# Routed items' rows turned on the way in and by VectorE, and GpSimd's row transfers kept to three in flight

**Trace summary.** The page is one execution under the profiler, slowest core; times in us unless marked ns, Lnnn a source line. Parts: engine busy times, 40 slices in busy tenths (PEclk is TensorE's granted clock), DMA queues, the critical chain, the costliest instruction groups (busy, mean ns, idle before and its releaser), DMA issues.

```text
span 2183.9 us, 44148 instructions
## 1 busy us (share of the span) xinstructions
PE 1991.9 (91%) x11870; PEld 1395.1 (64%) x11870; DVE 1419.2 (65%) x3810; ACT 1226.2 (56%) x3036; POOL 1454.2 (67%) x2052
## 2 busy tenths in 40 slices
PE   5888999899885999999999999999999499999995
PEld 4444544544334777777777776777777377777774
DVE  4767788787875776444675787647775164666656
ACT  2565676676754565555566565645656255555542
POOL 1434455454662888888730887888778588858757
PEclk8797898899986999999999999999999799999998
DMA  4296678655606545666654666536656356767633
GB/s 114 37 242 132 194 213 192 157 121 95 119 11 174 178 154 196 203 202 198 190 165 146 192 201 198 182 121 186 196 179 203 112 183 197 223 213 212 194 94 100
DMA packets 262467, 361.47 MB, mean 166 GB/s; under 512 B 51552, under 2 KB 226976, under 8 KB 261536
## 3 DMA queue, kind: packets, MB, share of 16 engines
q1 hardware_dynamic: 224608, 256.35, 41.8%
q0 software_dynamic: 36864, 100.71, 14.4%
q10 hardware_dynamic: 768, 1.57, 0.5%
HBM read 209.34 MB, written 180.22 MB: 178 GB/s over the span
## 4 chain that ended last, share of the span: by engine, by line
PE 53%; POOL 7%; DVE 4%; issue 3%; ACT 1%; DMA 1%; DVEq 0%; SPq 0%; ACTq 0%; POOLq 0%
PE ffn_psum L1761 28%; PE ffn_psum L1790 14%; PE ffn_psum L1770 5%; PE ffn_psum L1729 5%; POOL xs L1323 2%; POOL rows L1338 2%; POOL spaced L1313 2%; PE ffn_psum L1742 0%; DVE ysh_sb L1634 0%; DVE al L1534 0%; DMA xin<-xs 0%; DVE acc L1634 0%; DVE ac L1529 0%; PE ffn_psum L1806 0%; ACT xn L1411 0%
## 5 line engine op out<-in xcount | busy, mean ns | idle before, releaser
L1761 PE MATMUL ffn_psum<-w,xt 128*128 (+1 forms) x2152 | 740.4, 467 | 14.6 <-issue 14.1
L1338 POOL DMA_INDIRECT rows<-ys,idx x384 | 376.4, 980 | 157.7 <-DMA ys<-yo 95.6
L1761 PEld LDWEIGHTS ffn_psum<-w,xt 128*128 128x128 f32 x2152 | 369.2, 192 | 147.7 <-issue 34.5
L1790 PE MATMUL ffn_psum<-wd,ah 128*128 (+1 forms) x1806 | 447.2, 316 | 7.4 <-DVE al L1534 6.1
L1364 ACT ACTIVATE sg<-ffn_psum 128x176 f32<-128x176 f32 x602 | 191.1, 317 | 457.3 <-PE ffn_psum L1761 342.8
L1534 DVE TENSOR_TENSOR al<-ffn_psum,ah 128x256 fp32r<-128x256 f32 x602 | 254.3, 422 | 220.1 <-ACT ah L1371 131.6
L470 DVE TENSOR_TENSOR a<-a 128x1024 f32<-128x1024 f32 (+2 forms) x304 | 328.6, 1105 | 101.1 <-ACT a L366 100.5
L366 ACT ACTIVATE a<-attn_psum 128x1024 f32<-128x1024 f32 (+1 forms) x320 | 290.6, 942 | 127.4 <-PE attn_psum L690 126.8
L1313 POOL TENSOR_TENSOR spaced<-f_ident 128x128 f32<-128x128 f32 x768 | 334.1, 435 | 18.8
L1323 POOL DMA_INDIRECT xs<-xn,idx x288 | 293.0, 1017 | 80.4 <-issue 46.9
L1790 PEld LDWEIGHTS ffn_psum<-wd,ah 128*128 128x128 f32 x1806 | 302.0, 191 | 29.0 <-issue 11.7
(11 more groups left out here) (193 smaller groups left out, 2675.3 us busy)
## 6 DMA issues: line engine op xcount, KB each, us to landing
xin<-xs SPq DMA_DIRECT2D x474, 128.0 KB
ys<-yo SPq DMA_DIRECT2D x474, 128.0 KB
acc<-x SPq DMA_DIRECT2D x24, 512.0 KB
qt<-by_head SPq DMA_DIRECT2D x42, 256.0 KB, 8.7
kt<-by_head SPq DMA_DIRECT2D x42, 256.0 KB, 8.8
xs<-x SPq DMA_DIRECT2D x3, 2944.0 KB, 20.1
by_head<-sq SPq DMA_DIRECT2D x14, 512.0 KB, 5.4
by_head<-cs SPq DMA_DIRECT2D x14, 512.0 KB, 6.8
```

Of the source, the lines that this page charges most:

```text
L1338: pool.indirect_dma_start(rowset(q, b)[:, k, :], None, ys[g % 3][0:NBK[g] * P, :], bass.IndirectOffsetOnAxis(at, 0)).then_inc(s_rows[j % 4 ...
L1761: last = pe.matmul(GU(n)[:, 0:wide], x[:, k * P:(k + 1) * P], of(k), start=k == 0, stop=k == KE - 1)
L1790: last = pe.matmul(Y(m), a[:, part * P:part * P + P], of(i), start=opens and j == 0, stop=closes(n) and j == len(terms) - 1, skip_group_ch ...
```

**Timings so far.**

- median of 3 runs: 2186.16 us (2178.75 to 2188.24)
- the profiled execution's span: 2183.9 us
- PE busy: 1991.9 us (91%), 11870 instructions
- weight loads of PE: 1395.1 us (64%)
- DVE busy: 1419.2 us (65%)
- ACT busy: 1226.2 us (56%)
- POOL busy: 1454.2 us (67%)
- hardware DMA queue q1: 224608 packets, 256.35 MB, 41.8% of 16 engines
- software DMA queue q0: 36864 packets, 100.71 MB, 14.4% of 16 engines

**Computes.**

```python
def _L0_ffn_ref(x, gate_w, w1, w2, shared_w1, shared_w2):
    xf = x.reshape(-1, Hd)
    shared_out = _silu_and_mul(xf @ shared_w1.T) @ shared_w2.T
    logits = xf @ gate_w.T
    probs = jax.nn.softmax(logits.astype(jnp.float32), axis=-1)
    routing_weights, selected = jax.lax.top_k(probs, TOP_K)          # TOP_K = 6
    combine = jnp.zeros((T, E), jnp.float32).at[jnp.arange(T)[:, None], selected].add(routing_weights).astype(x.dtype)
    gate_up = jnp.einsum('th,eoh->teo', xf, w1)
    act = _silu_and_mul(gate_up)
    moe_out = jnp.einsum('te,tei,ehi->th', combine, act, w2)
    return (moe_out + shared_out).reshape(B, S, Hd)
...
x = x + _L0_attn_a_ref(_layernorm(x, axis=-1), ...)
x = x + _L0_ffn_ref(_layernorm(x, axis=-1), ...)
x = x + _L0_attn_b_ref(_layernorm(x, axis=-1), ...)
x = x + _L0_ffn_ref(_layernorm(x, axis=-1), ...)
```

**Modification.** Routed rows are no longer turned by TensorE. They are loaded in pairs of blocks, by four transfers for a pair: transfer a takes columns 64a to 64a+63 of every row and puts them in partitions 32a to 32a+31, row by row, in pieces of 256 bytes. A VectorE transpose of 32x32 squares (`turn_rows`) then gives xt. The feature index that a partition of xt holds is thereby another one, so the routed experts' gate-up weights are first copied once, DRAM to DRAM, to `w1_turned` in that order, and their loads start later. ScalarE's copy and TensorE's transposes stay for the shared and the gate-only items. GpSimd's additions are gone; instead every indirect transfer waits until the one three before it has landed, on three semaphores in turn. The schedule's costs are changed for routed items: 0.16 more for VectorE, 0.91 instead of 1.0 for an item.

```diff
--- before.py
+++ after.py
@@ -42,6 +42,7 @@
 LAG = 8
 LAGS = 4
 BLOCKS_MAX = 87
+TB = 32
 ROUND = 1.5 * 2.0 ** 23
 SLOTS = []
 
@@ -917,7 +918,7 @@
 
             dve_t = max(dve_t, t + 0.4)
             if item is not None and item[0] != "L":
-                dve_t += 0.44 + (0.08 if item[0] == "S" and item[3] == 0 else 0)
+                dve_t += 0.44 + (0.08 if item[0] == "S" and item[3] == 0 else 0) + (0.16 if item[0] == "R" else 0)
             if split < SPLITS and (n in (FIRST + 2, FIRST + 3) or n > 0 and n % 4 == 2):
                 dve_t += 0.38
                 split += 1
@@ -956,7 +957,7 @@
                 break
             extra = 0.7 if any(w[0] == "ranks" for w in at_pe.get(n, ())) else 0.0
             t = max(t, dve_t - 2.45)
-            t += (0.25 if item and item[0] == "L" else 1.0) + extra
+            t += (0.25 if item and item[0] == "L" else 0.91 if item and item[0] == "R" else 1.0) + extra
             n += 1
 
         while pool_t <= t:
@@ -1001,6 +1002,7 @@
         U32, I32 = mybir.dt.uint32, mybir.dt.int32
         xs = SLOTS
         ys = [nc.dram_tensor(f"ys{i}", (BLOCKS_MAX * P, E), F32, kind="Internal").ap() for i in range(3)]
+        w1_turned = nc.dram_tensor("w1_turned", (P, FM, KE * 2 * P), F32, kind="Internal").ap()
         shared = nc.dram_tensor("ysh", (2, B, NT, P, E), F32, kind="Internal").ap()
 
 
@@ -1020,14 +1022,19 @@
         closes = lambda n: is_r(n) or items[n][0] == "S" and items[n][3] == 1
         late = lambda n: items[n][0] == "S" and items[n][1] in PUT_OFF
         gates = lambda n: items[n][0] == "L" or items[n][0] == "S" and items[n][3] == 0 and items[n][1] not in GATE_FIRST
-        TIX, OIX, RIX, FIX, LIX = ([sum(f(i) for i in range(n)) for n in range(NI + 1)]
-                                   for f in (own_x, closes, is_r, full, gates))
+        pe_turns = lambda n: own_x(n) and not is_r(n)
+        TIX, OIX, RIX, FIX, LIX, PIX = ([sum(f(i) for i in range(n)) for n in range(NI + 1)]
+                                        for f in (own_x, closes, is_r, full, gates, pe_turns))
         XIX = lambda n: TIX[n + 1] - 1
+        SX = lambda n: PIX[n + 1] - 1
         USERS = {}
         for n in range(NI):
             USERS[XIX(n)] = n
         R_ITEMS = [n for n in range(NI) if is_r(n)]
         LAST = {g: max(n for n in range(NI) if items[n][:2] == ("R", g)) for g in range(len(GROUPS))}
+        PAIRS = [n for n in R_ITEMS if items[n][2] % 2 == 0]
+        PAIR = {n: len([k for k in PAIRS if k <= n]) - 1 for n in R_ITEMS}
+        both = lambda n: items[n][2] + 1 < NBK[items[n][1]]
         S_LAST = {q: items.index(("S", q, B - 1, 1)) for q in range(TT)}
         by_time = lambda table: {n: [k for k in table if table[k] == n] for n in set(table.values())}
 
@@ -1043,8 +1050,8 @@
         xn5 = sb("xn5", [P, 5, B, E])
         acc = sb("acc", [P, 3, B, E])
         ysh = sb("ysh_sb", [P, 2, B, E])
-        NXI, NY = 5, 4
-        xin = sb("xin", [P, NXI, E])
+        NXI, NY = 3, 4
+        xin = sb("xin", [P, NXI, 2, E])
         xt = sb("xt", [P, 3, E])
         sg = sb("sg", [P, 2, IH])
         ac = sb("ac", [P, 2, 240])
...
@@ -1122,9 +1128,13 @@
         s_out = [sem(f"f_out{i}") for i in range(3)]
         s_xi = [sem(f"f_xi{i}") for i in range(NXI)]
         s_ys = [sem(f"f_ys{i}") for i in range(NY)]
-        s_rows = [sem(f"f_rows{i}") for i in range(4)]
-        s_sc = [sem(f"f_sc{g}") for g in range(len(GROUPS))]
-        SCATTERED = [16 * TOPK * B * len(tiles) for tiles in GROUPS]
+        s_rows = [[sem(f"f_rows{i}_{k}") for k in range(3)] for i in range(4)]
+        s_sc = [[sem(f"f_sc{g}_{k}") for k in range(3)] for g in range(len(GROUPS))]
+
+        def scattered(engine, g):
+
+            for k in range(3):
+                engine.wait_ge(s_sc[g][k], 16 * TOPK // 3 * B * len(GROUPS[g]))
 
         def stored(engine, n):
 
@@ -1157,13 +1167,22 @@
             def gate_up_rows(i):
                 e, at = EXPERTS[i], 0
                 for c, lo, hi in pieces(e * IH, e * IH + IH):
-                    of = w1[:, c].rearrange("p (k g f) -> p k g f", k=KE, g=2)[:, :, :, lo:hi]
+                    of = (w1 if e >= NX else w1_turned)[:, c].rearrange("p (k g f) -> p k g f", k=KE, g=2)[:, :, :, lo:hi]
                     width = WE + NX if e == NX else WE
                     to = (ws[:, 0:KE * width] if e == NX else w[:, min(e, NX), 0:KE * width]).rearrange("p (k n) -> p k n", k=KE)
                     for k in range(KE):
                         sp.dma_start(to[:, k, 0:WE].rearrange("p (g f) -> p g f", g=2)[:, :, at:at + hi - lo],
                                      of[:, k]).then_inc(s_ws if i < 2 else s_w1, 16)
                     at += hi - lo
+
+            def turn_weights():
+
+                for a in range(P // TB):
+                    for k in range(KE):
+                        lo = (KE * TB * a + TB * k) % P
+                        of = w1[lo:lo + TB, 0:FM].rearrange("p c (k n) -> k p c n", k=KE)[KE * TB * a // P]
+                        to = w1_turned[TB * a:TB * a + TB].rearrange("p c (k n) -> k p c n", k=KE)[k]
+                        sp.dma_start(to, of).then_inc(s["turned"], 16)
 
             def down_rows(i):
                 e, to = EXPERTS[i], stage(i)
@@ -1181,12 +1200,16 @@
 
             def block_rows(n):
                 _, g, i = items[n]
-                r = RIX[n]
+                p = PAIR[n]
+                count = 2 if both(n) else 1
                 if i == 0:
-                    sp.wait_ge(s_sc[g], SCATTERED[g])
-                if r >= NXI:
-                    sp.wait_ge(s["t"], XIX(R_ITEMS[r - NXI]) + 1)
-                sp.dma_start(xin[:, r % NXI], xs[g % 3][i * P:i * P + P, :]).then_inc(s_xi[r % NXI], 16)
+                    scattered(sp, g)
+                if p >= NXI:
+                    sp.wait_ge(s["xd"], RIX[PAIRS[p - NXI + 1]])
+                of = xs[g % 3][i * P:(i + count) * P, :].rearrange("(j r) (a n) -> a r j n", r=TB, n=KE * TB)
+                for a in range(P // TB):
+                    to = xin[TB * a:TB * a + TB, p % NXI, 0:count].rearrange("r i (c n) -> r (i c) n", n=KE * TB)
+                    sp.dma_start(to, of[a]).then_inc(s_xi[p % NXI], 16)
 
             def block_out(n):
                 m = OIX[n]
@@ -1248,18 +1271,23 @@
             sp.wait_ge(s["taps_d"], 1)
             sp.wait_ge(s["taps_a"], 3)
             load_rows(2)
-            early = 2
+            turn_weights()
+            early = wanted = 2
             SUMS = by_time(SUMS_AT)
             OUTS = by_time({q: POS["conv", q] + 3 if q < NT else POS[("more", q) if q in PUT_OFF else ("rows", q, B - 1)] + 3 for q in range(TT)})
             LOADS_AT = by_time({q: POS["norm", 0, q - 3] + 1 for q in range(3, NT)})
             for n in range(FIRST, END):
                 for i in ([early] if n % 4 == 1 and early < len(EXPERTS) else []):
-                    gate_up_rows(i)
                     down_rows(i)
                     early += 1
+                for i in ([wanted] if n > 0 and n % 4 == 3 and wanted < len(EXPERTS) else []):
+                    if i == 2:
+                        sp.wait_ge(s["turned"], 16 * KE * P // TB)
+                    gate_up_rows(i)
+                    wanted += 1
                 for q in LOADS_AT.get(n, ()):
                     load_rows(q)
-                if 0 <= n + 4 < NI and is_r(n + 4):
+                if 0 <= n + 4 < NI and n + 4 in PAIRS:
                     block_rows(n + 4)
                 if 0 <= n - 5 < NI and closes(n - 5) and not late(n - 5):
                     block_out(n - 5)
@@ -1303,26 +1331,25 @@
                 pool.wait_ge(s["minus"], k + 1)
                 pool.tensor_tensor(minus, minus, r, ALU.mult).then_inc(s["root"], 1)
 
-            spaces = [0]
-
-            def space():
-
-                spaces[0] += 1
-                if spaces[0] > 1:
-                    pool.wait_ge(s["space"], spaces[0] - 1)
-                pool.tensor_tensor(spaced[:], ident[:], ident[:], ALU.add).then_inc(s["space"], 1)
+            flown = []
+
+            def three_in_flight(signal, value):
+
+                if len(flown) >= 3:
+                    pool.wait_ge(*flown[-3])
+                flown.append((signal, value))
 
             def scatter(q, b):
                 g = GROUP[q]
                 if b == 0 and q == GROUPS[g][0]:
                     pool.wait_ge(s["idx"], g + 1)
                     if g >= 3:
-                        pool.wait_ge(s["t"], XIX(LAST[g - 3]) + 1)
+                        pool.wait_ge(s["xd"], RIX[LAST[g - 3]] + 1)
                 for k in range(TOPK):
+                    three_in_flight(s_sc[g][k % 3], 16 * (TOPK // 3 * local(q, b) + k // 3 + 1))
                     at = idx[:, g % 3, local(q, b), k:k + 1]
                     pool.indirect_dma_start(xs[g % 3][0:NBK[g] * P, :], bass.IndirectOffsetOnAxis(at, 0), xn(q)[:, b, :],
-                                            None).then_inc(s_sc[g], 16)
```

(55 more changed lines are left out.)

**Forecast.** The prediction took TensorE to bound the kernel while routed items run. From 2186 us it took 104 for TensorE's transposes and 20 for GpSimd, and added 25 for late loads and contention: 2087 us, between 2025 and 2155.

**Effect.** Slower: a run takes 0.79% more time than it did.

The changed kernel takes 2198.52 us (median of 9 runs, 2191.63 to 2202.14) against 2183.84 us for the kernel before beside it. The ratio, estimated from all these runs, is 1.0079, 95% interval [1.0054, 1.0103] (the two medians alone give 1.0067): a small but clear loss, where 2087 us had been forecast.

What follows compares the result with a forecast made beforehand.

Steps and rivals of the forecast that it cites:

- TensorE sets the pace while routed items run: Routed items: TensorE is the limit, so time taken off it there comes off the path.
- 474 x 0.22 = 104 us: Routed items: dropping TensorE's two transposes of loaded rows saves 0.22 us on each of 474 items, 104 us.
- 20 us for GpSimd without its additions: Group starts and the end: 768 additions gone, 44 us on the chain; three transfers in flight return some, 20 us counted.
- VectorE at 0.79 of a stretch: Routed stretch: 474 transposes at 0.42 us add 199 us; VectorE reaches 0.79 and should follow, delayed when row sums bunch.
- The strongest way to a loss: Routed loads: pieces cost 46 ns, DMA engines saturate, items wait about 0.3 us, about 2233 us; chance of slower 0.09.
- The term of 25 us for late loads: Routed loads: small pieces expected cheaper than the 46 ns bound; 25 us added for late loads and contention.

**Why the forecast of 2087 us was wrong.**

**What was right.** The forecast held that TensorE sets the pace while routed items run. Taking its two transposes off did shorten an item from 2.22 to 2.00 us on the chain where nothing else stood in the way; 474 x 0.22 = 104 us were freed on TensorE. The forecast also counted 20 us for GpSimd without its additions. That part was a gain: done alone in the kernel before, it took the time from 2186.0 to 2149.8 us, 36 us.

**The step that failed: the order was taken as given.** The sum priced the operations that the diff adds and removes, and passed over two constants in it: 0.16 more for VectorE and 0.91 instead of 1.0 for a routed item, in a host-side function that decides at which item each engine does which side job. With them, VectorE's sums, norms and tables of places move to later items. The places of groups 3, 4 and 5, which had been ready 38, 48 and 81 items before the routed items of the group ahead ran out, came 3 items after, and 7 and 22 before. The 72 scatters of group 3 took 98 us on GpSimd, and until a group's last one has landed none of its items can run. So VectorE waited 62.3, 73.1 and 25.4 us for the first rows of groups 3, 4 and 5, and TensorE stood idle behind it for 161 us in all, where the kernel before had 29. This is the main cause of the outcome, and it is shown from both sides. With the two constants alone put back, the changed kernel took 2132.6 us instead of 2198.5, and the waits fell to 24.8 us. With the two constants alone put into the kernel before, it took 2348.0 us instead of 2186.0, with 213.6 us of such waits. The new order was not all loss: outside these waits the changed kernel ran its items 67 us faster than with the old order (1084.1 us against 1151.5), which is why 136 us less of waits brought only 66.

The Trainium skill, page "Perfetto Trace Analysis", section "Optimization Strategies", says that when the matmul engine is idle waiting for others one should optimize the engines that block the critical path. This trace agrees only with care: the releaser nearest to TensorE's idle time was VectorE's transpose (161.2 us), which had itself waited 162.4 us for a load, that load for scatters, and the scatters' start for 21.5 us for VectorE's table. What had to be mended was not the speed of one of these engines: GpSimd had even become faster, a scatter followed the last in 1.27 us instead of about 1.65.

**The second step: VectorE's transposes do not fit into its slack.** The forecast set 0.42 us for one (0.44 was measured), found VectorE at 0.79 of a stretch, let it follow "with some delays", and put nothing in the sum for them. But its load is not even. Where the six weighted additions of one set of gathered rows fall, they fill 2.7 us of VectorE, the transposes stand in line with them, and the routed item behind them took 3.2 us instead of 2.0. With the turned rows in the old order VectorE held 10% of the chain, with GpSimd's part alone 3%. Turning only half of each block there (0.30 instead of 0.44 us, 64 us of VectorE's time) made the kernel 34 us faster. In the old order turning the rows brings only 2149.8 - 2132.6 = 17 us, and the traces say where the 104 us went. From the first turned rows to the last, long waits taken off, the kernel with GpSimd's part alone needs 1184.2 us and the one with turned rows 1151.5: 33 us less, so about 71 of the 104 were taken back. And the first routed item comes 15 us later (867.0 instead of 852.0 us), behind the copy of the weights; 33 - 15 = 18. That the 71 us are all VectorE's is an estimate by difference: the run with half transposes shows 34 of them. The Trainium skill, page "VectorE: DVE Perf Modes", section "Rules for kernel authors", gives the DVE transpose as the fastest for 32x32 blocks and TensorE for 128x128. Here the two TensorE transposes of a block's 128x256 cost 0.22 us of the chain, and VectorE's one took 0.44 us of its time, so the move pays only as far as VectorE has time to spare.

**The third step: the wrong danger was named.** The strongest way to a loss was held to be the 256-byte pieces, at up to 46 ns each. Measured, an extra piece cost 4 ns of an engine, and loading whole rows in the changed kernel left the long waits at 160.7 us. Nor does the price of that way, 2233 us, follow from its terms: a wait of 0.3 us less a gain of 0.22 us is 0.08 us an item and 2224 us, not 0.1 and 2233. The term of 25 us for late loads is near a measured cost by luck: the loads were not late, but the one-time copy of the weights, which the sum does not name, stood ahead of the first routed item. With whole rows and without the copy that item came 14 us earlier in the new order (847.1 instead of 861.5 us) and 20 us in the old (846.7 instead of 867.0). The chain of the changed kernel passes through the issue of the copy's eight transfers, from 678.67 to 691.77 us.

**The account.** From 2186 us: 36 us gained by GpSimd's part (no additions, three transfers in flight); 17 us gained by the turned rows with all that they cost; 66 us lost by the new order (2132.6 to 2198.5). The same order had cost 162 us with the old way of working. The two constants were not run one by one. By the schedule's own account they need each other for the full harm: 19 units without a routed item with neither, 34 with only the 0.16, 43.5 with only the 0.91, 105.75 with both. Nor was there a run of any placement of VectorE's side jobs that would suit the new costs, so what the change could give in a good order stays open.

**What to carry to other kernels.**

A constant in a function that places work is a change of the program, and can outweigh every instruction that the diff adds. Before summing durations, ask how far ahead of its use each hand-over comes (here, how many items are left when the next group's places are ready) and recompute that for the new order; it takes no chip. Costs nearer to the truth do not make a greedy schedule better (one that decides item by item, without looking ahead): told that VectorE has less room and that an item is shorter, it put off the very jobs that the next group needed. When work is moved to an engine with slack, read that slack in the stretches where its own work bunches, not as an average.

**What the runs showed of the hardware.**

- Cutting 1 KB rows into 256-byte pieces, DRAM to SBUF, took hardly more of the DMA engines. In 200 us with nearly equal bytes (26.60 and 26.74 MB) the hardware queue's packets took 1408 us of the engines for 30,706 of them, 46 ns each, and 1568 us for 68,817, 23 ns each: 4 ns for each extra one. The Trainium skill, page "DMA: Bandwidth & Descriptors", section "Why small descriptors are slow (HBM only)", names a fixed overhead of about 3 bus cycles on the 8 of a 256-byte packet. The measured cost agrees with it: as an estimate from that page's figures, at its 32 bytes a cycle the mean packet of the 30,706, 866 bytes, is 27 + 3 cycles, its 46 ns are 1.5 ns a cycle, and 3 cycles for an extra packet are 4.6 ns, beside 4.2 measured (160 us / 38,111). The runs do not tell the parts of that overhead.
- A VectorE transpose of 128x256 in float32 took 439 ns and one of 128x128 took 303 ns: half the columns saved 31%.
- The weights' copy, DRAM to DRAM in eight transfers, kept the SP queue for 13.1 us in issuing. Between 680 and 700 us the DMA engines stood at a share of 1.07 and 333 GB/s, and TensorE was busy for 4.53 us. In the same kernel without the copy and with whole rows it was 0.57, 157 GB/s and 11.79 us (length, PE, PEld, DVE, ACT, POOL, PEclk, DMA, GB/s; with the copy, then without):

```profile
680.00:700.00 20.00, 4.53 (x21) 3.46 (x19) 4.51 (x20) 10.99 (x26) 3.73 (x10) 0.59 1.07 333
...
680.00:700.00 20.00, 11.79 (x52) 10.56 (x53) 12.21 (x65) 13.10 (x34) 6.31 (x16) 0.54 0.57 157
```
